# A scratch tensor without its channel groups, and column products one channel pair at a time

## The diff under test

The scratch tensor x3 is laid out as (sample, row, phase, channel, column) where it was (sample, row, channel group, phase, channel in group, column), and the tile `X3` of the inverse stage follows it. The store of the convolution stage still writes runs of 4 x 56 numbers. Its reload reads four such runs per row where it read one of 16 x 56. The load of the inverse stage reads four runs of 8 x 56 numbers per row where it read one of 32 x 56. VectorE reads the tile with other strides. In `pass_inverse` the column product is issued for one channel pair at a time: pairs 0 and 1 ahead, then in each step the pair two further on and the row products of one pair. Before, two pairs' column products came together, and then the row products of two pairs.

```diff
             def store(e, cg):
...
-                    sp.dma_start(d["x3"][e, :, cg, ph].rearrange("(b r) c y -> r b (c y)", r=RB),
+                    sp.dma_start(d["x3"][e, :, ph, cg * CG:cg * CG + CG, :].rearrange("(b r) c y -> r b (c y)", r=RB),
                                  X3[rows, cg % 2].rearrange("r b c y -> r b (c y)")).then_inc(x3out[cg % 2], 16)
...
                 for t in range(T):
-                    act.dma_start(XR[:, cg % 2, t], d["x3"][e, t * R:t * R + R, cg]).then_inc(x3in[cg % 2], 16)
+                    act.dma_start(XR[:, cg % 2, t].rearrange("p k c y -> p k (c y)"),
+                                  d["x3"][e, t * R:t * R + R, :, cg * CG:cg * CG + CG, :]
+                                  .rearrange("p k c y -> p k (c y)")).then_inc(x3in[cg % 2], 16)
...
-        X3 = z.sb("X3", [R, NLG, T, LG // CG, NP, CG, NY])
+        X3 = z.sb("X3", [R, NLG, T, NP, LG, NY])
...
-                    sp.dma_start(X3[:, lg, t], d["x3"][e, t * R:t * R + R, lg * (LG // CG):(lg + 1) * (LG // CG)])\
+                    sp.dma_start(X3[:, lg, t], d["x3"][e, t * R:t * R + R, :, lg * LG:lg * LG + LG, :])\
                       .then_inc(xin[lg], 16)
...
             def over_columns(e16, par, cp):
-
-                after(pe, sem["vev_done"], e16 + cp)
-                for two in range(2):
-                    for k in range(2):
-                        half = slice(64 * k, 64 * k + 64)
-                        last = pe.matmul(PS[:, 2 * two + k, 0:W],
-                                         UT[half, par].rearrange("b a h (q c) -> b (a h q) c", c=C // 2)[:, :, cp + two],
-                                         Di[half, :], start=True, stop=True)
-                last.then_inc(sem["vps_ready"], 2)
+                after(pe, sem["vev_done"], e16 + (cp - 1))
+                for k in range(2):
+                    half = slice(64 * k, 64 * k + 64)
+                    last = pe.matmul(PS[:, 2 * (cp % 2) + k, 0:W],
+                                     UT[half, par].rearrange("b a h (q c) -> b (a h q) c", c=C // 2)[:, :, cp],
+                                     Di[half, :], start=True, stop=True)
+                last.then_inc(sem["vps_ready"], 1)
...
                     over_columns(e16, par, 0)
-                    for cp in range(0, 16, 2):
+                    over_columns(e16, par, 1)
+                    for cp in range(16):
                         if cp + 2 < 16:
                             over_columns(e16, par, cp + 2)
                         over_rows(e16, cp)
-                        over_rows(e16, cp + 1)
...
-                                    X3[:, lg, t, k // 2, :, 2 * (k % 2) + c, :], ALU.add)
+                                    X3[:, lg, t, :, 2 * k + c, :], ALU.add)
...
-    for name, shape in (("x1", (B, H, W, C)), ("x2", (B, ROWS2, NP, C, NY)), ("x3", (B, ROWS3, NCG, NP, CG, NY)),
+    for name, shape in (("x1", (B, H, W, C)), ("x2", (B, ROWS2, NP, C, NY)), ("x3", (B, ROWS3, NP, C, NY)),
```

## The program it belongs to

```python
# --- layer 2: 7x7 Gaussian, each channel by itself ---
y = lax.conv_general_dilated(x, W, window_strides=(1, 1), padding='SAME', ..., feature_group_count=C)
return jax.nn.relu(y + b) * SIGMA ** 2
...
# --- layer 3: keep 64 x 64 modes, mix channels, transform back ---
xd = jsp_fft.dct(xt, type=2, axis=-1, norm='ortho')
xf = jnp.fft.rfft(xd, axis=-2, norm='ortho')
xtr = xf[..., :kX, :kY]
y = jnp.einsum('ijab,ejab->eiab', R, xtr)
...
yr = jnp.fft.irfft(yp, n=nX, axis=-2, norm='ortho')
yd = jsp_fft.idct(yr, type=2, axis=-1, norm='ortho')
...
x = x + _L2_conv_ref(_gn(x), L2_conv_W, L2_conv_b)
x = x + _L3_conv_ref(_gn(x), L3_conv_R_real, L3_conv_R_imag)
```

## The kernel as it stood

| | |
|---|---|
| time, median of 3 | 7897.14 us (7895.37 to 7898.78) |
| profiled execution, its time | 7895.37 us |
| its span | 7893.4 us |
| PE (TensorE) busy | 6643.0 us, 84% |
| DVE (VectorE) busy | 5414.0 us, 69% |
| ACT (ScalarE) busy | 3975.7 us, 50% |
| DMA mean rate | 149 GB/s |
| row products, L1528 | 1024 of 560 ns, 426.8 us busy |
| adding x3, L1574 | 1024 of 538 ns, 416.9 us busy; 176.0 us of idle time before it end with TensorE |
| issue to landing, medians | x3 loads of the inverse stage 15.1 us, reloads of the convolution stage 5.0 us |

### Profiler output for the unedited kernel

One profiled execution on the slowest core, in us unless ns is written; L12 is line 12 of the kernel. 1 busy time (PEld: TensorE's weight loads), 2 busy tenths in 40 slices (PEclk: granted clock), 3 DMA queues, 4 the chain that ended last, 5 costly groups with the idle time before them and its releaser, 6 DMA issues. The chain is left out here.

```text
span 7893.4 us, 108046 instructions
## 1 busy us (share of the span) xinstructions
PE 6643.0 (84%) x35680; PEld 4233.2 (54%) x35680; DVE 5414.0 (69%) x10777; ACT 3975.7 (50%) x5926; POOL 334.2 (4%) x274
## 2 busy tenths in 40 slices
PE   5888888788888878858999988999999999724998
PEld 2444455444444444536777764666666666623444
DVE  7888888888888888854776675555555555366665
ACT  4777877777777877852222223343434343300211
POOL 0000000000000000001000000000000000000111
PEclk9988988888888989978999999999999999767999
DMA  1111111111111111046666668676666666389999
GB/s 80 72 72 71 71 36 44 66 72 72 72 72 72 72 72 71 34 140 187 211 209 206 198 199 211 168 181 167 176 171 172 176 172 175 85 310 282 352 360 337
DMA packets 664657, 1176.73 MB, mean 149 GB/s; under 512 B 201842, under 2 KB 511586, under 8 KB 651202
## 3 DMA queue, kind: packets, MB, share of 16 engines
q1 hardware_dynamic: 597442, 916.81, 37.8%
q10 hardware_dynamic: 47104, 140.54, 6.6%
q0 software_dynamic: 19712, 114.31, 3.7%
HBM read 706.59 MB, written 464.91 MB: 148 GB/s over the span
## 5 line engine op out<-in xcount | busy, mean ns | idle before, releaser
L451 PE MATMUL a_PS<-a_H,a_band 128*128 128x448 f32 x5120 | 2192.8, 585 | 360.5 <-DVE a_H L556 233.5
L451 PEld LDWEIGHTS a_PS<-a_H,a_band 128*128 128x128 f32 x5120 | 1025.8, 206 | 1377.0 <-issue 1101.9
L1263 PE MATMUL d_PS<-d_N,d_Bd 128*128 128x504 f32 x3072 | 1370.2, 598 | 69.5 <-ACT d_R L1368 45.6
L365 ACT ACTIVATE a_L<-a_PS,a_eps 128x896 f32<-128x896 f32 x1024 | 1024.2, 1000 | 442.7 <-PE a_PS L451 441.6
L1263 PEld LDWEIGHTS d_PS<-d_N,d_Bd 128*128 128x128 f32 x3072 | 575.0, 193 | 721.2 <-issue 716.6
L1444 DVE TENSOR_TENSOR d_X<-d_R,d_X 128x504 f32<-128x504 f32 x512 | 347.7, 679 | 860.9 <-ACT d_R L1368 859.6
L374 ACT ACTIVATE a_X<-a_L,a_alp 128x224 f32<-128x224 f32 x1024 | 816.6, 798 | 5.0 <-DVE a_L L565 4.8
L563 DVE TENSOR_TENSOR a_L<-a_L 128x1792 f32<-128x1792 f32 x256 | 517.6, 2022 | 359.0 <-ACT a_L L365 358.9
L1368 ACT ACTIVATE d_R<-d_PS,d_b 128x504 f32<-128x504 f32 x512 | 346.7, 680 | 765.8 <-PE d_PS L1263 677.8
L1121 DVE SCALAR_TENSOR_TENSOR c_XO<-c_PS,c_XC 128x128 f32<-128x128 f32 x1792 | 470.8, 406 | 312.5 <-PE c_PS L993 312.5
L1574 DVE TENSOR_TENSOR e_OUT<-e_PS,e_X 112x224 f32<-112x224 f32 x1024 | 416.9, 538 | 220.4 <-PE e_PS L1528 176.0
(11 more groups left out here) (188 smaller groups left out, 7548.9 us busy)
## 6 DMA issues: line engine op xcount, KB each, us to landing
d_X<-tmp_x SPq DMA_DIRECT2D x512, 252.0 KB, 5.1
a_X<-in_x SPq DMA_DIRECT2D x32, 3584.0 KB, 19.1
c_XC<-tmp_x SPq DMA_DIRECT2D x224, 512.0 KB, 4.7
tmp_x<-d_X SPq DMA_DIRECT2D x512, 204.8 KB
tmp_x<-a_X SPq DMA_DIRECT2D x32, 3136.0 KB, 18.3
tmp_x<-c_XO SPq DMA_DIRECT2D x128, 784.0 KB, 6.9
d_XR<-tmp_x ACTq DMA_DIRECT2D x256, 392.0 KB, 5.0
e_X<-tmp_x SPq DMA_DIRECT2D x128, 784.0 KB, 15.1
```

Of the source, the lines that this page charges most:

```text
L365: act.activation(out, PS[:, b0:b0 + 2, 0:2 * W], ACT.Ln, bias=eps[:, 0:1]).then_inc(sem["ln_done"], 1)
L451: last = pe.matmul(PS[:, 2 * (j % 2) + k, 0:2 * W], band[:, pos, :], Hb[:, u % 2, level, y1:y1 + HALF, :].rearrange("p y c -> p (y c)"), s ...
L1263: last = pe.matmul(PS[:, c % 2, 0:NW], Bd[:, c * 3 + s, :], N2[:, c % 4, :, s:s + NY], start=(s == 0), stop=(s == 2))
```

## Expected

The prediction took TensorE to bound the convolution stage, and transfers to hold up the inverse stage between samples. Transfers +17, earlier sample starts -9 and switches +5 us summed to +13 us: 7910 us, range 7884 to 7940.

## Timing with the edit

New time over old: 1.009, so slower.

The changed kernel takes 7968.35 us (median of 4, 7959.32 to 7972.02) where the kernel before takes 7897.96 us (median of 4): a ratio of 1.009, 95% interval 1.0076 to 1.0105, so about 70 us slower. The profiled executions have spans of 7970.4 and 7893.4 us.

What follows compares the result with a forecast made beforehand.

Steps and rivals of the forecast that it cites:

- that term: Inverse stage, x3 loads: 43,008 more packets at 13 ns on 16 engines, 35 us, half taken because queues overlap: +17 us.
- The start of a sample: Inverse stage: TensorE's new order removes its 1.15 us wait for ScalarE per sample, at most 18 us; half counted: -9 us.
- The switches: Inverse stage: doubled switches from row to column products cost 0.19 us each, 21 us of TensorE time, mostly hidden: +5 us.
- the two terms of the order: Inverse stage, TensorE's new order: earlier sample starts, -9 us, and added switches from row to column products, +5 us.
- The convolution stage: TensorE, busy 2015 of 2100 us, bounds it at a DMA share of 0.65; the reload in runs of 896 bytes vanishes.
- The way to the other side: Inverse stage: 1,792-byte runs and switches cost nothing, earlier starts show in full, 18 us: 7879 us; faster had chance 0.13.

## Looking back

### Why the prediction was wrong

The prediction had the direction by its sum (+13 us) but gave 45% to no change and a range that ended at 7940 us; the kernel took 7968 us, 70 us more than before.

- **The main cause.** The x3 loads of the inverse stage come in four packets per row of 7,168 bytes where they came in one, in a stage whose DMA engines are full (a share of 1.04). The kernel before with only the landing tile padded, so that the same memory is read in the same order but in pieces of 1,792 bytes, took 67 us more (ratio 1.0081, 1.0064 to 1.0099). The new layout alone took 80 us more, of which 14 lie in the convolution stage. VectorE's waits for these loads grew from 44.4 us to 89.4 us, and to 121.1 us with the layout alone; there the waits also cost TensorE some of its clock (0.95 to 0.93 in the stage, 14 us more of busy time for the same work).
- **The step that failed: the size of that term.** The prediction named this mechanism, priced a packet at 13 ns, which gives 35 us for 43,008 packets on 16 engines, and then halved it to 17 us because queues overlap. It measured 66 to 67 us. Halving had no row behind it: the share of the DMA engines stood at 1.04 before, so they had no idle time to take the packets in. And the full 35 us was short too. At the head of the stage, before any output store, an extra packet costs about 14 ns by an estimate from the rates (282 GB/s fall to 255), close to the price; over the whole stage, beside output stores, the engines' packet time grows by 26 ns per extra packet, or 71 us, and the stage by 55 to 69 us. What raises the price beside the stores is not shown. It can be the DMA engines, or SP's queue, which issues both the x3 loads and the modes behind them: it is taken up with x3 loads for 12 to 25 us a sample where it was for about 5 in all samples but one, and with the tile padded it hardly pauses, where it paused for 10 to 14 us a sample before.
- **The start of a sample.** The prediction said: 1.15 us less waiting for ScalarE, visible in half the samples, -9 us. The wait fell to 0.27 us in the trace, and no time was won: TensorE's order alone made the kernel 13 us slower (ratio 1.0016, 1.0005 to 1.0026).
- **The switches.** The prediction said: 0.19 us for each added switch from row to column products, 21 us of TensorE time, of which 5 us show. That priced one direction only. Groups of eight column instructions took 1.17 us to the next group and groups of four 0.72, so 0.27 us is fixed; groups of eight and four row instructions took 3.19 and 1.69, so 0.19 us is fixed. Together 0.46 us for each of seven added switches there and back, 52 us of TensorE time over 16 samples; the busy time in the trace grew by 39 us with the order alone. That most of it would hide behind transfers was right, but the balance was not: the two terms of the order, -9 and +5 us, were to win 4 us, and the order alone lengthened the stage by 14 us. With the layout changed the order costs nothing that can be measured.
- **The convolution stage.** The prediction said: the cut reload vanishes behind TensorE. The packets do vanish there, at a DMA share of 0.65: with the reload cut in the landing tile alone the ratio was 1.0005 (0.9995 to 1.0014). But ScalarE issues these reloads itself, and an issue whose reads are scattered in device memory takes 0.60 us (median) where it took 0.32. Four of them stand at the head of a sample in front of the copy from PSUM that TensorE needs: 2.91 us for 1.85. The stage grew by 14 to 18 us, which fits 1.06 x 16 = 17 us, and TensorE's wait for that copy grew from 45.6 to 56.8 us. That the longer issue is the cause is argued from these figures; no run changed it alone. The prediction asked what the transfer costs the DMA engines and not what the issue costs the engine that makes it.
- **The way to the other side** supposed that runs of 1,792 bytes cost nothing and that a switch costs nothing. The Trainium skill, "DMA: Bandwidth & Descriptors", section "Specifications", gives 512 bytes as the smallest transfer for line rate. By that, runs of 1,792 bytes should be as good as runs of 7,168; here the rate fell from 282 to 255 GB/s (means of three executions each, 271 to 297 and 247 to 259), so the measurement decides against it for this pattern. The same page, section "Why small descriptors are slow (HBM only)", states a fixed overhead per packet, and the direction agrees.

### What to carry to other kernels

Where the DMA share stands at 1.0, as here, added packets have no idle time to hide in: count the packets of a new layout in memory and in the tile (the shorter run of the two decided here), and take their full price as the least they cost, without halving it. Here they cost nearly twice that price. Where an engine that feeds another one issues the transfers, look also at how long it needs to issue them; with scattered reads in device memory each issue took longer here although the DMA engines had room. Grouping small matmuls of the same kind spreads the cost of a switch over more of them, in both directions; where transfers set the pace, as here, little of that shows.

### What the runs showed of the hardware

- The time to issue a load followed the shape of its reads in device memory more than the number of packets: the shortest issue of an x3 load took 0.318 us when the tile alone was cut into four runs, and 0.565 us when the memory was.
- Moving the large x3 loads from SP's queue to GpSimd's, beside the output stores, left the small packets of the modes (128 bytes) alone on SP's queue, and they came later, not sooner: landing after 11.0 us (median) for 6.2, with ten issues taking 169.36 us. The kernel took 3.3% longer.
- The fixed cost of a group of matmuls differed with its kind: 0.27 us for column products with 64 rows of weights (groups of eight and four instructions in 1.17 and 0.72 us), 0.19 us for row products with 128 (3.19 and 1.69 us). Both are estimates from two group sizes.
